# Layer normalisation rows moved from GpSimd and VectorE to ScalarE in a fused transformer kernel

## The chip, the cores and the metric

One core of one Trainium2 chip runs the whole kernel. The metric is the device time of one execution in microseconds (us). Engines: TensorE (PE, matrix products; PEld its weight loads), VectorE (DVE), ScalarE (ACT), GpSimd (POOL), SyncE (SP, issues the DMAs). The engines run their own instruction lists in order and wait for one another by semaphores.

## The reference

Eight residual steps on `x` of 16 x 128 tokens of width 128, float32. `g` are eight given gates:

```python
def _layernorm(x, axis=-1, eps=1e-05):
    m = jnp.mean(x, axis=axis, keepdims=True)
    v = jnp.var(x, axis=axis, keepdims=True)
    return (x - m) / jnp.sqrt(v + eps)

x = x + tanh(g_xattn[0]) * L0_xattn(layernorm(x), ctx)      # phase 0: causal linear attention
x = x + tanh(g_ffn[0])   * L0_ffn(layernorm(x), ...)        # phase 1: MoE, 8 experts of 256, top 2
x = x + tanh(g_xattn[1]) * L1_xattn(layernorm(x), ctx, ...) # phase 2: softmax attention, one head
x = x + tanh(g_ffn[1])   * L1_ffn(layernorm(x), ...)        # phase 3: MoE, 16 experts of 128 and a shared one
x = x + tanh(g_xattn[2]) * L2_xattn(layernorm(x), ctx, ...) # phase 4: 16 heads of 8
x = x + tanh(g_ffn[2])   * L2_ffn(layernorm(x), ...)        # phase 5: slots with a GRU
x = x + tanh(g_xattn[3]) * L3_xattn(layernorm(x), ctx, ...) # phase 6: 16 heads, half of them at half resolution
x = x + tanh(g_ffn[3])   * L3_ffn(layernorm(x), ...)        # phase 7: MoE, 32 experts of 64 and a shared one
```

Every expert computes `silu(x Wg) * (x Wu)`, times the token's routing weight, times `Wd`. Each step starts with the normalisation `(x - mean) * rstd` of each token's row; that is what the change moves.

## The kernel before

The tokens stay in SBUF as `X`, 128 tokens on the partitions, 16 tiles of 128 columns; four tiles are a group (512 columns). The work is laid out by hand, engine by engine, in three long stretches:

- `STREAMS[0]` runs phases 1 and 3 over the four groups each. Phase 2 (the "riding heads") rides on it: its steps for group g are inserted at fixed chunks behind group g's MoE result (table `RIDE`, `u` = first chunk of the next group + 12).
- the heads (phases 4 and 6, with phase 5 riding on them).
- `STREAMS[1]` runs phase 7.

A stream is a list of chunks; a chunk is 128 hidden units for 512 tokens. There are 16, 18 and 17 chunks to a group in phases 1, 3 and 7: 136 chunks in the first stream, 68 in the second. In chunk n TensorE makes the gate product (three matmuls, lines 855 to 857) and the up product (the same lines), then what is hooked to that chunk, then the down projection of chunk n-8 (`LAG`, line 930). ScalarE makes the SiLU (line 1058), VectorE the product of gate and up (line 1209), GpSimd the multiplication with the routing weight (line 1172, against a row that SP has stored and broadcast, `bcs`). The gate product of chunk n needs the bank that the SiLU of chunk n-2 has read.

The normalisation of a group has four steps: VectorE's `norm_stats` (statistics, mean `mv[:, :, 0]` and variance, and `var` = variance + eps, line 239), GpSimd's `power` (`rstd` = `var` to the power -0.5, line 1152), the application to four tiles, and TensorE's transpose (line 960). In the MoE streams the application stands on GpSimd (`apply` in `stream_pool`, line 1157): four tiles at once ahead of the stream's chunks for the second group, and for later groups one tile behind each of four chunks, two to five chunks behind `norm_stats`, eight chunks ahead of the transpose at the earliest. In the riding attention the statistics are VectorE's at chunk u, the power GpSimd's at u+1 (line 846), the application VectorE's at u+3 (line 815), the transpose TensorE's at u+4 (line 752). TensorE waits for `xhat_ready` or `ride_xhat`.

ScalarE's list in a chunk: the SiLU; the copy of the routing weights `w_row` (`turned_act`, line 903) in some chunks, which starts SP's store and broadcast of the weight rows; then hooks; then the ride's steps; then `weights_hi` (line 293), which splits the weights of phase 3.

Of the kernel before, what the change touches and what calls it, by code (L numbers as in the profile page):

```python
# [20 lines left out]
ALU = mybir.AluOpType  # L21
ACT = mybir.ActivationFunctionType
AX = mybir.AxisListType

P = 128
NB = 16
GB = 4
NG = NB // GB
# [32 lines left out]
LAST = NG * len(MAIN)  # L61
# [76 lines left out]
def build(nc, small_d, const_d, constb_d, x_d, ctx_d, mask_d, moe_d, out_d, wrow_d):  # L138
    with ExitStack() as ctx:
        def sb(name, shape, dt=F32):  # L140
            return ctx.enter_context(nc.sbuf_tensor(name, shape, dt))
# [9 lines left out]
        def sem(name):  # L151
            if name not in sems:
                sems[name] = ctx.enter_context(nc.semaphore(name))
            return sems[name]
# [38 lines left out]
        mv = sb("mv", [P, GB, 2])  # L193
        var = sb("var", [P, GB])
        rstd = sb("rstd", [P, GB])
        minus_half = sb("minus_half", [P, GB])
        spare = sb("spare", [P, 2])

# [24 lines left out]
        def token_tile(g, j):  # L223
            return X[:, bass.ds(g * TG + j * P, P)]
# [6 lines left out]
        def norm_stats(st, g):  # L231

            for j in range(GB):
                st.add(nc.vector.bn_stats(out=stats[:, j, :], in_=token_tile(g, j)))
            st.settle()
            for j in range(GB):
                st.add(nc.vector.bn_aggr(out=mv[:, j, :], in_=stats[:, j, :]))
            st.settle()
            nc.vector.tensor_scalar(var[:], mv[:, :, 1], LN_EPS, None, ALU.add).then_inc(sem("var_ready"), 1)

        def norm_apply(dve, g, s, h):
# [316 lines left out]
        x_hi = [x_hi0_r[:], area1.tile([P, TG], shared_r)]  # L558
        x_lo = [x_lo0_r[:], area1.tile([P, TG], shared_r)]
        k2, q2, v2, pr2, pn2, pt2, aq2, xr, xr_t = (area1.tile([P, TG]) for _ in range(9))  # L560
        mx2, nb2, rs2, ri2, var2, rstd2 = (sb(n, [P, GB]) for n in ("mx2", "nb2", "rs2", "ri2", "var2", "rstd2"))
        mv2 = sb("mv2", [P, GB, 2])
        R = B[5]
        SCALE2 = float(P) ** -0.5
# [120 lines left out]
        class Stream:  # L685
# [41 lines left out]

        RIDE = dict(
            pe={1: ("k",), 2: ("v",), 4: ("xt",), 5: ("q",), 6: ("score",), 10: ("turn",), 11: ("av",), 12: ("out",)},
            act={1: ("k",), 4: ("xt",), 5: ("q",), 7: ("exp",), 10: ("turn",)},  # L730
            dve={0: ("stats",), 2: ("v",), 3: ("apply",), 6: ("max",), 8: ("norm",), 11: ("add_q",), 12: ("update",)},
            pool={1: ("power",), 4: ("bias",)},
        )
        STREAMS = (Stream((1, 3), True), Stream((7,), False))
# [43 lines left out]
        def ride_act(act, g, what):  # L778
            if what == "k":
                act.wait_ge(sem("ride_k"), g + 1)  # L780
                nc.scalar.activation(k2, R[:], ACT.Identity, bias=bcols[:, 1:2]).then_inc(sem("ride_k_ready"), 1)
            elif what == "xt":
                act.wait_ge(sem("ride_xt"), g + 1)
                nc.scalar.copy(xr_t, R[:]).then_inc(sem("ride_xhat_t"), 1)
            elif what == "q":
                act.wait_ge(sem("ride_q"), g + 1)
                nc.scalar.activation(q2, R[:], ACT.Identity, bias=bcols[:, 0:1]).then_inc(sem("ride_q_ready"), 1)
            elif what == "exp":
                act.wait_ge(sem("ride_nb"), g + 1)
                for j in range(GB):  # L790
                    ins = nc.scalar.activation(pr2[:, tiles(j)], R[:, tiles(j)], ACT.Exp, bias=nb2[:, j:j + 1],
                                               scale=SCALE2, accum_out=rs2[:, j:j + 1])
                ins.then_inc(sem("ride_exp"), 1)
            else:
                act.wait_ge(sem("ride_turned"), g + 1)
                nc.scalar.copy(pt2, R[:]).then_inc(sem("ride_pt"), 1)

        def ride_dve(dve, st, g, what):
# [5 lines left out]
            if what == "stats":  # L804
# [3 lines left out]
                for j in range(GB):  # L808
                    st.add(v.bn_aggr(out=mv2[:, j, :], in_=stats[:, j, :]))
                st.settle()  # L810
                v.tensor_scalar(var2[:], mv2[:, :, 1], LN_EPS, None, ALU.add).then_inc(sem("ride_var"), 1)
            elif what == "apply":
                dve.wait_ge(sem("ride_rstd"), g + 1)
                for j in range(GB):
                    ins = v.tensor_scalar(xr[:, tiles(j)], token_tile(g, j), mv2[:, j, 0:1], rstd2[:, j:j + 1],
                                          ALU.subtract, ALU.mult)
                ins.then_inc(sem("ride_xhat"), 1)
            elif what == "v":
                dve.wait_ge(sem("ride_v"), g + 1)
                v.tensor_copy(v2, R[:]).then_inc(sem("ride_v_ready"), 1)  # L820
# [21 lines left out]
        def ride_pool(pool, g, what):  # L842
            gp = nc.gpsimd
            if what == "power":
                pool.wait_ge(sem("ride_var"), g + 1)
                gp.tensor_tensor(rstd2[:], var2[:], minus_half[:], ALU.pow).then_inc(sem("ride_rstd"), 1)
            else:
                pool.wait_ge(sem("ride_xhat"), g + 1)
                x = X[:, g * TG:(g + 1) * TG].rearrange("p (j d) -> p j d", j=GB)
                gp.tensor_tensor(x, x, bias2[:].unsqueeze(1).to_broadcast([P, GB, P]), ALU.add)\  # L850
                    .then_inc(sem("ride_biased"), 1)
# [196 lines left out]

        def stream_act(act, run):
            n0 = run.n0  # L1050
            for n, (G, i) in enumerate(run.chunks):
                p, g = run.groups[G]
                if i == LAG and G > 0:
# [5 lines left out]
                if (p, n) == (1, 1):  # L1059
                    turned_act(act, 1)  # L1060
                elif (p, n) == (7, 2):
                    heads_turned_act(act, 6, NG - 1)
                elif (p, n) == (7, 4):
                    result_act(act, 6, run.step(0) - 1)
                elif (p, n) == (7, 6):
                    turned_act(act, 7)
                H = run.hook("xt", n - 1)
                if H is not None and run.step(H) + 1 < LAST:
                    s = run.step(H) + 1
# [76 lines left out]
        def stream_pool(pool, run):  # L1146
# [3 lines left out]
            def power(s):  # L1150
                pool.wait_ge(sem("var_ready"), s + 1)
                gp.tensor_tensor(rstd[:], var[:], minus_half[:], ALU.pow).then_inc(sem("rstd_ready"), 1)

            def apply(s, js):
                pool.wait_ge(sem("rstd_ready"), s + 2)
                for j in js:
                    ins = gp.tensor_scalar(xhat[s % 2][:, j * P:(j + 1) * P], token_tile(s % NG, j),
                                           mv[:, j, 0:1], rstd[:, j:j + 1], ALU.subtract, ALU.mult)
                if GB - 1 in js:
                    ins.then_inc(sem("xhat_ready"), 1)  # L1160

            power(run.step(1))
            apply(run.step(1), range(GB))
            for n, (G, i) in enumerate(run.chunks):
                p, g = run.groups[G]
                m = MOE[p]
# [8 lines left out]
                H = run.hook("stats", n - 1)  # L1175
                if H is not None and run.step(H) + 2 < LAST:
                    power(run.step(H) + 2)
                for j in range(GB):
                    H = run.hook("stats", n - 2 - j)
                    if H is not None and run.step(H) + 2 < LAST:  # L1180
                        apply(run.step(H) + 2, (j,))
                for g, what in run.rides("pool", n):
                    ride_pool(pool, g, what)
                if run is STREAMS[0] and G + 1 == len(run.groups) and 11 <= i < 11 + HEAD_TILES:
# [64 lines left out]
        def tiles(j):  # L1249
            return slice(j * P, (j + 1) * P)  # L1250
# [944 lines left out]
```

## Time and profile before

| | |
|---|---|
| time, median of 3 runs | 892.06 us (890.34 to 894.78) |
| the profiled execution | 890.04 us, of which the span is 888.2 us |
| granted clock of TensorE, mean | 0.974 of full speed |
| PE busy | 831.8 us (94%) |
| PEld busy | 566.7 us (64%) |
| DVE busy | 518.2 us (58%) |
| ACT busy | 407.4 us (46%) |
| POOL busy | 471.9 us (53%) |

Busy times are the engines' recorded instructions. Matmuls are pipelined and their ends are modelled, so TensorE's share says where it stands still rather than how well it is used. The stretches of the span: up to about 28 us phase 0, to 382 us the first stream, to 712 us the heads, then the second stream.

### The profile page before, as it was taken

The page shows a single profiled execution, that of the slowest core. Times are in us where ns is not written, and L with a number is a line of the kernel's source. Part 1 is how long each engine was busy: PE and PEld are TensorE (multiplying, and loading weights), DVE is VectorE, ACT ScalarE, POOL GpSimd, SP SyncE. Part 2 cuts the span into 40 slices and gives each one's busy share as a digit, 9 for nine tenths or more (in the row PEclk, how much of TensorE's full clock was granted, in tenths as well). Part 3 has the DMA queues.
Part 4 walks back from the last instruction along what each step waited for, and adds up shares of the span by engine and source line. Part 5 has one row for each costly group of instructions (what it writes and reads, how often), then busy time and mean ns, then how long its engine had stood idle before and what let it go on. Part 6 is the DMA issues. An engine that isn't in the chain of part 4 may idle for free.

```text
span 888.2 us, 13578 instructions
## 1 busy us (share of the span) xinstructions
PE 831.8 (94%) x4427; PEld 566.7 (64%) x4427; DVE 518.2 (58%) x1444; ACT 407.4 (46%) x730; POOL 471.9 (53%) x449
## 2 busy tenths in 40 slices
PE   5999999998899999999998999897999988999998
PEld 4866676666566666666665656555566665666664
DVE  6866555684847474345565847585755567465431
ACT  2444362635344242336666556655555643424221
POOL 5685747475564656475544433353455329474553
PEclk9999999999999999999998979998999999999999
DMA  9202201114322233322431312221123015414241
GB/s 314 98 13 96 72 24 61 55 47 156 124 79 85 92 108 99 107 83 52 113 76 57 77 55 55 78 55 42 43 54 79 19 31 162 134 62 152 70 155 54
DMA packets 44726, 75.29 MB, mean 85 GB/s; under 512 B 8976, under 2 KB 9360, under 8 KB 44528
## 3 DMA queue, kind: packets, MB, share of 16 engines
q1 hardware_dynamic: 44512, 74.42, 27.4%
q8 instruction: 36, 0.59, 0.3%
q14 instruction: 34, 0.28, 0.1%
q10 hardware_dynamic: 144, 0.01, 0.0%
HBM read 56.11 MB, written 1.51 MB: 65 GB/s over the span
## 4 chain that ended last, share of the span: by engine, by line
PE 59%; DVE 6%; ACT 4%; issue 2%; POOL 0%; ACTq 0%; DVEq 0%; POOLq 0%
PE Y L930 12%; PE B L857 6%; PE B L855 6%; PE B L856 6%; PE B L1492 5%; PE B L1511 4%; PE B L1473 3%; PE B L1479 3%; PE B L1472 2%; PE T L1303 2%; PE Y L1364 1%; DVE mxh L1755 1%; DVE xhat L1739 1%; ACT shared L1373 1%; PE Y L1418 1%
## 5 line engine op out<-in xcount | busy, mean ns | idle before, releaser
L1172 POOL TENSOR_TENSOR shared<-shared,bcs 128x512 f32<-128x512 f32 x192 | 247.2, 1292 | 196.2 <-DVE shared L1209 176.4
L1209 DVE TENSOR_TENSOR shared<-shared,B 128x512 f32<-128x512 f32 x204 | 139.6, 687 | 207.1 <-PE B L857 160.8
L1058 ACT ACTIVATE shared<-B 128x512 f32<-128x512 f32 x204 | 121.5, 598 | 281.4 <-PE B L857 278.7
L930 PE MATMUL Y<-shared,down_lo 128*128 128x512 f32 x408 | 209.3, 599 | 0.0
L1699 POOL TENSOR_TENSOR shared_r<-shared_r,const 128x512 fp32r<-128x512 f32 (+1 forms) x128 | 117.4, 947 | 101.6 <-PE B L1473 80.4
L1755 DVE TENSOR_REDUCE mxh<-B 128x4 fp32r<-128x512 f32 (+1 forms) x128 | 79.1, 619 | 102.8 <-PE B L1473 102.4
L1635 ACT COPY shared<-B 128x512 f32<-128x512 f32 (+1 forms) x128 | 64.7, 505 | 76.3 <-PE B L1492 76.3
L1625 ACT ACTIVATE shared<-B 128x512 f32<-128x512 f32 (+1 forms) x128 | 69.6, 544 | 53.1 <-PE B L1479 51.9
L930 PEld LDWEIGHTS Y<-shared,down_lo 128*128 128x128 f32 x408 | 72.6, 190 | 21.1 <-issue 9.5
L855 PE MATMUL B<-shared_r,gate_hi 128*128 128x512 f32 x102 | 80.9, 793 | 0.0
L855 PE MATMUL B<-x_lo_r,gate_hi 128*128 128x512 f32 x102 | 77.4, 759 | 0.4 <-ACT shared L1058 0.4
L1473 PE MATMUL B<-shared_r 128*128 128x512 f32 (+1 forms) x128 | 69.7, 544 | 5.3 <-ACT shared L1625 5.3
L1492 PE MATMUL B<-const,shared 128*128 128x128 f32 x448 | 74.1, 284 | 0.0
L1492 PEld LDWEIGHTS B<-const,shared 128*128 128x128 f32 x448 | 55.8, 146 | 23.0 <-issue 13.4
L1479 PE MATMUL B<-mxh,minus_r 128*128 128x512 f32 (+1 forms) x128 | 48.9, 382 | 0.6 <-DVE mxh L1755 0.5
L1511 PE MATMUL B<-shared,vh 128*32 128x128 f32 x768 | 42.2, 293 | 0.0
L855 PE MATMUL B<-x_lo_r,up_hi 128*128 128x512 f32 x102 | 41.2, 404 | 0.0
L857 PE MATMUL B<-x_hi_r,gate_lo_r 128*128 128x512 f32 x102 | 41.1, 402 | 0.0
L856 PE MATMUL B<-x_hi_r,up_hi 128*128 128x512 f32 x102 | 41.0, 401 | 0.0
L856 PE MATMUL B<-x_hi_r,gate_hi 128*128 128x512 f32 x102 | 40.9, 401 | 0.0
L857 PE MATMUL B<-x_hi_r,up_lo_r 128*128 128x512 f32 x102 | 40.8, 400 | 0.0
L855 PE MATMUL B<-shared_r,up_hi 128*128 128x512 f32 x102 | 40.3, 395 | 0.0
(303 smaller groups left out, 1479.8 us busy)
## 6 DMA issues: line engine op xcount, KB each, us to landing
bcs<-wrow SPq DMA_DIRECT2D x96, 256.0 KB, 3.6
shared_r<-shared_r SPq DMA_DIRECT2D x256, 64.0 KB, 2.0
bcs<-wrow SPq DMA_DIRECT2D x128, 128.0 KB, 2.9
gate_lo<-in_moe SPq DMA_DIRECT2D x9, 256.0 KB, 5.3
up_lo<-in_moe SPq DMA_DIRECT2D x9, 256.0 KB, 5.7
down_lo<-in_moe SPq DMA_DIRECT2D x9, 256.0 KB, 3.7
small<-in_small SPq DMA_DIRECT2D x1, 1372.5 KB, 12.0
X<-in_x SPq DMA_DIRECT2D x4, 256.0 KB, 5.1
```

What stands on the lines that cost most here:

```text
L855: nc.tensor.matmul(out, w_hi[w][:, cols], lo, start=start, stop=False)
L856: nc.tensor.matmul(out, w_hi[w][:, cols], hi, start=False, stop=False)
L857: return nc.tensor.matmul(out, w_lo[w][:, cols], hi, start=False, stop=stop)
L930: nc.tensor.matmul(Y[:], w_raw[2][:, at:at + P], hid[(n0 + c) % HIDDEN], start=(i == 0), stop=(i == m["NC"] - 1))\
L1058: nc.scalar.activation(sg[(n0 + n) % ACTIVE], B[n % GATES][:], ACT.Silu).then_inc(sem("sg_ready"), 1)
L1172: gp.tensor_tensor(hid[(n0 + n) % HIDDEN], hid[(n0 + n) % HIDDEN], bcs[(PLACE.k0[p] + r // m["PER"]) % BROADCAST], ALU.mult)\
L1209: nc.vector.tensor_tensor(hid[(n0 + n) % HIDDEN], sg[(n0 + n) % ACTIVE], up[:], ALU.mult)\
L1473: mm(out, qh[a][:, cols], k_each[a % 2][:, :, cols], start=(p == 6), stop=True)\
L1492: ins = nc.tensor.transpose(PT[:, c], es[u % 2][:, c], ident)
L1511: ins = mm(PV[a % 2][VW * i:VW * (i + heads), j * w:(j + 1) * w], val, pt[u % 2][:, i // heads * w:(i // heads + 1) * w], start=True, stop ...
L1699: ins = nc.gpsimd.tensor_tensor(k_each[a % 2][:, i, cols], kh[a % 2][:, cols].bitcast(F32), K("rowmask")[:, i:i + 1].to_broadcast([P, TG * ...
L1755: v.tensor_reduce(mxh[n % 2][0:w, :], SC[n % 2][0:w, 0:4 * w].rearrange("p (i k) -> p i k", i=4), AX.X, ALU.max).then_inc(sem("max_ready"), 1)
```

## The change

The application of `rstd` and the mean becomes one ScalarE instruction to a tile, `Identity(rstd * x + offset)` with `offset = -mean * rstd`. VectorE's `norm_stats` (also where the heads call it) and the ride's statistics get one operation more, the negated mean; GpSimd's `power` in the streams and in the ride gets a 128x4 multiplication behind it, which waits for the power's own result. In the streams ScalarE takes two tiles behind the SiLU three chunks behind `norm_stats` and two in the next; for the second group two in chunks 3 and 4 (first stream) or 5 and 6 (second stream). There the w_row copy of chunk 6 stands ahead of the second pair. In the ride ScalarE takes all four at u+3. The heads and phases 0 and 5 keep their VectorE application.

```diff
@@ norm_stats
+            nc.vector.tensor_scalar(neg_mean[:], mv[:, :, 0], -1.0, None, ALU.mult)
             nc.vector.tensor_scalar(var[:], mv[:, :, 1], LN_EPS, None, ALU.add).then_inc(sem("var_ready"), 1)
@@ RIDE
-            act={1: ("k",), 4: ("xt",), 5: ("q",), 7: ("exp",), 10: ("turn",)},
-            dve={0: ("stats",), 2: ("v",), 3: ("apply",), 6: ("max",), 8: ("norm",), 11: ("add_q",), 12: ("update",)},
+            act={1: ("k",), 3: ("apply",), 4: ("xt",), 5: ("q",), 7: ("exp",), 10: ("turn",)},
+            dve={0: ("stats",), 2: ("v",), 6: ("max",), 8: ("norm",), 11: ("add_q",), 12: ("update",)},
@@ ride_act
+            elif what == "apply":
+                act.wait_ge(sem("ride_offset"), g + 1)
+                for j in range(GB):
+                    ins = nc.scalar.activation(xr[:, tiles(j)], token_tile(g, j), ACT.Identity,
+                                               bias=offset2[:, j:j + 1], scale=rstd2[:, j:j + 1])
+                ins.then_inc(sem("ride_xhat"), 1)
@@ ride_dve
+                v.tensor_scalar(neg_mean2[:], mv2[:, :, 0], -1.0, None, ALU.mult)
                 v.tensor_scalar(var2[:], mv2[:, :, 1], LN_EPS, None, ALU.add).then_inc(sem("ride_var"), 1)
-            elif what == "apply":
-                dve.wait_ge(sem("ride_rstd"), g + 1)
-                for j in range(GB):
-                    ins = v.tensor_scalar(xr[:, tiles(j)], token_tile(g, j), mv2[:, j, 0:1], rstd2[:, j:j + 1],
-                                          ALU.subtract, ALU.mult)
-                ins.then_inc(sem("ride_xhat"), 1)
@@ ride_pool
                 gp.tensor_tensor(rstd2[:], var2[:], minus_half[:], ALU.pow).then_inc(sem("ride_rstd"), 1)
+                pool.wait_ge(sem("ride_rstd"), g + 1)
+                gp.tensor_tensor(offset2[:], neg_mean2[:], rstd2[:], ALU.mult).then_inc(sem("ride_offset"), 1)
@@ stream_act
+            def apply(s, js):
+                act.wait_ge(sem(f"offset_ready{n0}"), s - run.step(0))
+                for j in js:
+                    ins = nc.scalar.activation(xhat[s % 2][:, j * P:(j + 1) * P], token_tile(s % NG, j), ACT.Identity,
+                                               bias=offset[:, j:j + 1], scale=rstd[:, j:j + 1])
+                if GB - 1 in js:
+                    ins.then_inc(sem("xhat_ready"), 1)
...
+                if n in (5, 6) if p == 7 else n in (3, 4):
+                    apply(run.step(1), (0, 1) if n in (5, 3) else (2, 3))
+                for late in (3, 4):
+                    H = run.hook("stats", n - late)
+                    if H is not None and run.step(H) + 2 < LAST:
+                        apply(run.step(H) + 2, (0, 1) if late == 3 else (2, 3))
@@ stream_pool
                 gp.tensor_tensor(rstd[:], var[:], minus_half[:], ALU.pow).then_inc(sem("rstd_ready"), 1)
-
-            def apply(s, js):
                 pool.wait_ge(sem("rstd_ready"), s + 2)
-                for j in js:
-                    ins = gp.tensor_scalar(xhat[s % 2][:, j * P:(j + 1) * P], token_tile(s % NG, j),
-                                           mv[:, j, 0:1], rstd[:, j:j + 1], ALU.subtract, ALU.mult)
-                if GB - 1 in js:
-                    ins.then_inc(sem("xhat_ready"), 1)
+                gp.tensor_tensor(offset[:], neg_mean[:], rstd[:], ALU.mult).then_inc(sem(f"offset_ready{run.n0}"), 1)
 
             power(run.step(1))
-            apply(run.step(1), range(GB))
...
-                for j in range(GB):
-                    H = run.hook("stats", n - 2 - j)
-                    if H is not None and run.step(H) + 2 < LAST:
-                        apply(run.step(H) + 2, (j,))
```

## Rows read from the trace of the kernel before

**Rows 1.** Windows by stage: length, busy time of each engine (instructions), TensorE's clock, DMA.
```profile
core 0: us, PE busy (x) PEld busy (x) DVE busy (x) ACT busy (x) POOL busy (x), PEclk, DMA share, GB/s
28.00:382.00 354.00, 343.42 (x1416) 237.21 (x1415) 213.14 (x583) 148.07 (x253) 213.46 (x181) 0.99 0.25 83
382.00:712.00 330.00, 306.17 (x2291) 201.54 (x2290) 197.72 (x513) 194.11 (x373) 149.60 (x160) 0.96 0.24 61
```
**Rows 2.** Waits: engine and line, whom for; us in total, times, longest.
```profile
PE B L752 <- DVE shared L815: 5.4, 4, 3.7
...
PE B L775 <- DVE shared L834: 4.2, 3, 2.6
...
PE T L954 <- DVE comb L613: 3.2, 1, 3.2
...
PE T L960 <- POOL xhat L1157: 2.0, 1, 2.0
```
**Rows 3.** Groups by line: the tiles of the two applications; busy us, mean ns, idle before.
```profile
L1157 POOL TENSOR_SCALAR xhat<-X,mv,rstd 128x128 f32<-128x128 f32 x44 | 36.0, 819 | 0.2
...
L815 DVE TENSOR_SCALAR shared<-X,mv,rstd 128x128 f32<-128x128 f32 x16 | 11.2, 765 | 0.2 <-POOL rstd L846 0.2
```
**Rows 4.** Timeline of TensorE, third ride: start us, us, what, idle before.
```profile
198.23 0.40 PE L857 MATMUL B<-x_hi_r,up_lo_r 128*128 128x512 f32 x1
202.35 0.63 PE L752 MATMUL B<-const,shared 128*128 128x128 f32 x4 [3.72 <-DVE shared L815]
```
**Rows 5.** Timeline of VectorE, same stretch.
```profile
197.39 4.82 DVE L815 TENSOR_SCALAR shared<-X,mv,rstd 128x128 f32<-128x128 f32 x4 [0.23 <-POOL rstd L846]
```
**Rows 6.** Timeline of ScalarE, same stretch.
```profile
195.73 0.60 ACT L1058 ACTIVATE shared<-B 128x512 f32<-128x512 f32 x1 [2.37 <-PE B L857]
196.23 0.56 ACT L903 COPY w_row<-T 16x512 f32<-16x512 f32 x1
196.69 0.72 ACT L293 CAST up_hi<-up_lo 128x640 fp32r<-128x640 f32 x1
197.96 0.60 ACT L1058 ACTIVATE shared<-B 128x512 f32<-128x512 f32 x1 [0.55 <-PE B L857]
```
**Rows 7.** Timeline of GpSimd, same stretch.
```profile
196.33 1.03 POOL L846 TENSOR_TENSOR rstd<-var,minus_half 128x4 f32<-128x4 f32 x1
```
**Rows 8.** Groups by line and form on ScalarE, columns as in rows 3.
```profile
L1058 ACT ACTIVATE shared<-B 128x512 f32<-128x512 f32 x204 | 121.5, 598 | 281.4 <-PE B L857 278.7 <-DVE shared L1209 2.1
...
L283 ACT ACTIVATE ysb<-Y,ybias,tgate 128x512 f32<-128x512 f32 x20 | 15.6, 782 | 18.7 <-PE Y L930 18.7
...
L1635 ACT COPY shared<-B 128x128 f32<-128x128 f32 x32 | 8.5, 265 | 22.6 <-PE B L1492 22.6
```
**Rows 9.** Window behind the third ride's wait.
```profile
203.20:206.60 3.40, 3.40 (x8) 2.24 (x7) 0.00 (x0) 1.00 (x2) 1.86 (x2) 0.50 0.99 348
```
**Rows 10.** Timeline of ScalarE, start of the last MoE phase.
```profile
723.70 0.60 ACT L1058 ACTIVATE shared<-B 128x512 f32<-128x512 f32 x1
...
726.02 0.56 ACT L903 COPY w_row<-T 32x512 f32<-32x512 f32 x1
```
**Rows 11.** Timeline of GpSimd, same stretch.
```profile
725.25 1.01 POOL L1152 TENSOR_TENSOR rstd<-var,minus_half 128x4 f32<-128x4 f32 x1 [27.74 <-DVE var L239]
...
732.07 6.40 POOL L1172 TENSOR_TENSOR shared<-shared,bcs 128x512 f32<-128x512 f32 x5 [2.58 <-DMA bcs<-wrow]
```
**Rows 12.** Timeline of TensorE, same stretch.
```profile
729.63 0.63 PE L960 MATMUL T<-const,xhat 128*128 128x128 f32 x4 [2.03 <-POOL xhat L1157]
...
734.55 1.10 PE L930 MATMUL Y<-shared,down_lo 128*128 128x512 f32 x2
```
**Rows 13.** Groups by line and form on GpSimd, columns as in rows 3.
```profile
L1699 POOL TENSOR_TENSOR shared_r<-shared_r,const 128x512 fp32r<-128x512 f32 x96 | 98.5, 1056 | 76.2 <-PE B L1473 55.1 <-DMA shared_r<-shared_r 20.6 <-PE Y L930 0.5
...
L1699 POOL TENSOR_TENSOR shared_r<-shared_r,const 128x256 fp32r<-128x256 f32 x32 | 18.9, 622 | 25.4 <-PE B L1473 25.3
```
**Rows 14.** Timeline of VectorE, start of the last MoE phase.
```profile
725.00 0.17 DVE L239 TENSOR_SCALAR var<-mv 128x4 f32<-128x4 f32 x1
725.08 0.69 DVE L1209 TENSOR_TENSOR shared<-shared,B 128x512 f32<-128x512 f32 x1
```
**Rows 15.** Window in the heads.
```profile
472.90:479.70 6.80, 6.80 (x38) 5.04 (x37) 3.88 (x17) 2.26 (x5) 1.01 (x1) 0.50 0.10 30
```

More of the change, by code:

```diff
@@ L195, in build @@
         rstd = sb("rstd", [P, GB])
+        neg_mean = sb("neg_mean", [P, GB])
+        offset = sb("offset", [P, GB])
         minus_half = sb("minus_half", [P, GB])
@@ L560, in build @@
         k2, q2, v2, pr2, pn2, pt2, aq2, xr, xr_t = (area1.tile([P, TG]) for _ in range(9))
-        mx2, nb2, rs2, ri2, var2, rstd2 = (sb(n, [P, GB]) for n in ("mx2", "nb2", "rs2", "ri2", "var2", "rstd2"))
+        mx2, nb2, rs2, ri2, var2, rstd2, neg_mean2, offset2 = (
+            sb(n, [P, GB]) for n in ("mx2", "nb2", "rs2", "ri2", "var2", "rstd2", "neg_mean2", "offset2"))
         mv2 = sb("mv2", [P, GB, 2])
```

## The prediction

> **What bounds the kernel now.** I read the windows by stage first. TensorE's matmul rows are busy for 343.4 of 354.0 us in the first two MoE phases with the second attention riding on them, and for 306.2 of 330.0 us in the heads [rows 1]. ScalarE, VectorE and GpSimd have room in both; ScalarE, which receives the work, stands at 148.1 of 354.0 us in the first. So an instruction taken from GpSimd or VectorE, or given to ScalarE, counts only where TensorE waits for it. The waits come next. ScalarE's SiLUs wait for TensorE, 278.7 us in all [rows 8]. The reader is to see in [rows 2] that TensorE waits for what the change touches in two places: 5.4 us in four times on the riding rows (VectorE line 815), 3.7 us of it in one, and 2.0 us once on the MoE rows (GpSimd line 1157, start of the last phase). The other two of [rows 2] are waits that the change may lengthen or shorten: for a route's weights (3.2 us, last phase) and for the ride's sum with q (4.2 us).
>
> **What is removed.** GpSimd loses 44 tiles of 819 ns, 36.0 us; VectorE loses 16 of 765 ns, 11.2 us of recorded busy time [rows 3]. GpSimd's gain I cost at nothing: eight chunks lie between a weighting and its down projection, and GpSimd was busy only 213.5 of 354.0 us. What is worth something is the riding wait.
>
> **The riding rows.** The large wait is the third ride. TensorE's last product before the transpose is issued at 198.23, so at its cadence of 0.23 us it could turn the rows at 198.47; it starts at 202.35 [rows 4]. VectorE's four tiles take from 197.39 to 202.21, 4.82 us, because they stand beside a busy GpSimd [rows 5]. After the change ScalarE does them behind its SiLU at 195.73 and the w_row copy at 196.23; the next instruction was issued at 196.69 [rows 6]. The offset must be there: GpSimd's power starts at 196.33 in the trace [rows 7], behind three tiles that fall away (2.4 us), so it would start near 194.0, end near 195.0, and the multiplication follows.
>
> The copy with a scale and an offset from a column each is not in the trace at 128 columns. From below, a plain copy of 128x128 is 265 ns; from above, the scaled and offset copy of 128x512 is 782 ns, which no narrowing will exceed. The same 512 columns as SiLU without columns take 598 ns, so the two columns cost 184 ns, and 265 + 184 = 449 ns is my estimate [rows 8]. Neighbours overlap by 0.10 us (0.60 us at 195.73, next at 196.23), so four take about 1.5 us: 196.69 to 198.2, ahead of 198.47. With 782 ns they end at about 199.5 and leave 1.1 us of wait; with 265 ns they end at 197.5. I take 449 ns: nothing is left of the 3.7 us. The other three rides (1.7 us together) have the same distance, one chunk, between the SiLU and the transpose, and no w_row copy there: their waits go too. Sum: -5.4 us. What is late next in each is TensorE itself; the SiLU issued at 197.96 moves to about 199, weights_hi of the same chunk with it, and the gate product two chunks on still has a bank.
>
> The Trainium skill speaks against the choice of engine: "ScalarE: Activation LUTs", section "Rules for kernel authors", sends additions and multiplications to VectorE. By that rule alone the rides would gain nothing, and the sum below would be a loss of 1.6 us; the 4.82 us of [rows 5] for four tiles decides against it. "SBUF — State Buffer", section "SBUF: two separate sides", says why: VectorE's fast modes and GpSimd hold one pair of ports exclusively, ScalarE has its own.
>
> **The clock.** From 203.2 to 206.6, right behind the 3.7 us wait, the granted clock is 0.50, so 1.2 instead of 2.4 GHz [rows 9]. If the wait goes, TensorE has no gap ahead of it, and 3.4 us at half speed give back 1.7 us. From both sides: 0, if the clock falls anyway, to 1.7. I take 1.7.
>
> **The last MoE phase.** Here the change adds a wait on ScalarE. Its SiLU of chunk 5 is issued at 723.70 and the w_row copy of chunk 6 at 726.02 [rows 10]; GpSimd's power starts at 725.25 and takes 1.01 us, and the first weighting starts at 732.07 when its broadcast row has landed [rows 11]; TensorE takes the transpose at 729.63 and the down projection that needs that weighting at 734.55 [rows 12]. After: the added multiplication of 128x4 on GpSimd. The line through 1056 ns at 512 columns and 622 ns at 256 [rows 13] meets 4 columns at about 0.2 us; the upper bound is the power of the same shape, 1.01 us. I take 0.2, being the same operation. So the offset is ready near 726.7, two tiles end at 727.5, SiLU 6 and w_row queue behind them and w_row starts at 727.9, 1.9 us late. SP stores and broadcasts it 1.9 us late, the first weighting ends at 735.2 instead of 733.35. The rows themselves are ready at about 729.2, 0.5 us before 729.63, so the down projection would come at 734.1 and waits to 735.2. Net: +0.7 us, where the 2.0 us wait alone would promise a gain of 2. Bounds: -0.5 (if the weighting still came in time) to +1.5 (multiplication 1.01 us). The second wait of ScalarE in this phase, behind GpSimd again at chunk 13, is covered: TensorE stands there 3.2 us for VectorE's route in any case.
>
> **VectorE's added negation.** Each of the 20 normalisations and four rides gets one more 128x4 operation. The twin beside it takes 0.17 us and the next follows it after 0.08 us [rows 14], so about 0.1 us each, from 0.08 up to 1.0 where GpSimd holds the ports (then the twin waits that much less). In the MoE phases this is hidden, but for 0.1 us ahead of the route in the last phase and 0.1 us in the first attention, where TensorE waits for VectorE. In the heads eight such operations precede a maximum on which TensorE's shift depends: +0.7 us with nothing to hide it, 0 to 1.4 (eight at 0.17). ScalarE's 44 MoE tiles, 0.35 us each in pairs, fall into its idle time; a late pair has about a chunk, 2.6 us (354.0 us over 136 chunks), before a gate product misses its bank.
>
> **Sum** against the profiled execution (span 888.2, time 890.04): -5.4 - 1.7 + 0.7 + 0.7 + 0.2 = -5.5 us, so 884.5. The median of the runs shown, 892.06, is 2.0 us above that execution; the forecast for a median is 892.06 - 5.5 = 886.6 us. Half a per cent, about what a measurement of this kernel can tell from no change, is 4.5 us.
>
> **Rivals.**
> A. *The copies are long.* At 782 ns a ride takes 2.8 us on ScalarE: the third keeps 1.1 us of its wait, the others about all of theirs. -2.6 - 1.7 + 1.6 = -2.7, or -1.0 if the clock falls all the same: about 890. For it: no row shows this form from SBUF. Against it: every ScalarE row shrinks with its columns [rows 8].
> B. *The wait moves on.* In the third ride the time won is lost at the sum with q, where TensorE already waits 2.6 us for VectorE ([rows 2], 4.2 us in all), if ScalarE's stretch of exponentials, weights and table loads before it sets the time. Then 3.7 and 1.7 are lost again: -1.7 + 1.6 = 0, so 892. Against it: that stretch is fed by the ride itself and would start earlier too.
> C. *The freed ports pay.* With 36 us of GpSimd gone, VectorE's small operations stop waiting, and the route's 3.2 us and the sum's 4.2 us shrink by half: -5.5 - 3.7 = -9.2, so 883. Against it: most of what holds the ports is the weighting, which stays.
> D. *Slower: the clock in the heads.* TensorE stands still for 23.8 of the heads' 330.0 us [rows 1], and behind one of these waits, from 472.9 to 479.7, the clock is 0.50 [rows 15], at a price of 3.4 us. The mean there is 0.96 [rows 1], so most waits don't do this. If 0.1 us more on VectorE before the others makes it fall three times more, that is +10.2 - 5.5 = +4.7: 896.8. It decides from the second such fall on. Against it: the same shift could spare one.
> E. *The change does nothing*: TensorE isn't held by the rows at all, and the waits are the profile's. Against it stands 3.7 us without a matmul; this is in B.
>
> **Chances.** Forecast 0.54 (its own range 884 to 889), A 0.14, B and E 0.11, C 0.13, D 0.08. Faster by over 0.5% (under 887.6): three quarters of the forecast and C, 0.54. Within: the rest of it, A, B, 0.38. Slower: 0.08. Range for 8 in 10: from 881 (C) to 892.5 (A and B inside).
>
> **What would show it.** Right: no wait of line 752's transposes for the rows, full clock behind the third; w_row in the last phase about 1.9 us later after chunk 5 and a wait of TensorE at the first weighted down projection; ScalarE tiles near 0.45 us; a GpSimd multiplication near 0.2 us. Wrong: a wait for the offset at a ride, tiles over 0.6 us, a longer wait at the sum with q, or a heads stage over 331 us.

## The result and the profile after

The changed kernel takes 887.83 us (median of 22 runs, 884.75 to 892.31), the kernel before beside it 892.39 us (22 runs, 886.60 to 895.56). The ratio is 0.9955, with a 95% interval of 0.9939 to 0.9970: 4.0 us faster, 2.7 to 5.4. The forecast was 886.6 us and -5.5 us. A second measurement later (12 runs) gave 0.9971 (0.9951 to 0.9992), -2.6 us. So the sign is settled; for the size the two measurements say 4.0 and 2.6 us, and their intervals together reach from 0.7 to 5.4.

The profiled execution of after takes 889.53 us (span 887.7), that of before took 890.04 (span 888.2): 0.5 us apart, although the medians are 4.6 us apart. Reading the two profiles against each other as they are would give the wrong answer; stages have to be compared, and over several executions. First the windows of after (columns as in [rows 1]; the third is a stretch inside the last MoE phase):

```profile
28.00:382.00 354.00, 348.78 (x1438) 242.01 (x1438) 204.51 (x581) 167.69 (x303) 194.80 (x165) 0.99 0.27 85
382.00:712.00 330.00, 304.87 (x2284) 200.28 (x2284) 199.34 (x539) 195.49 (x374) 145.28 (x156) 0.96 0.23 59
747.40:754.20 6.80, 3.37 (x8) 1.99 (x9) 4.28 (x17) 0.09 (x1) 3.76 (x3) 0.50 0.01 4
```

In the first stretch TensorE is busy 5.4 us longer than in [rows 1]: the waits of the rides are gone. Work has moved as meant: ScalarE 148.1 to 167.7 us, GpSimd 213.5 to 194.8, VectorE 213.1 to 204.5. The third window lies around TensorE's wait for the route's weights: 6.8 us at a granted clock of 0.50 (1.2 GHz). Behind the same wait the first profile of before has 3.4 us of it:

```profile
752.80:756.20 3.40, 3.40 (x9) 2.31 (x8) 0.16 (x1) 1.05 (x2) 3.40 (x4) 0.50 0.00 0
```

The waits of TensorE that answer to [rows 2] (engine and line, whom for; us in total, times, longest):

```profile
PE T L961 <- DVE comb L617: 4.7, 1, 4.7
...
PE B L779 <- DVE shared L839: 4.1, 3, 2.7
...
PE T L967 <- ACT xhat L1062: 1.8, 1, 1.8
PE B L862 <- DVE shared L1220: 1.3, 2, 0.8
...
PE Y L937 <- POOL shared L1187: 0.7, 1, 0.7
```

The 5.4 us for the ride's rows have no row any more. The sum with q has kept its wait (4.2 to 4.1 us). The last MoE phase has lost 0.2 us at its rows (2.0 to 1.8), but gained 0.7 at a down projection, 1.3 at two up products and 1.5 at the route's weights (3.2 to 4.7).

The third ride, first TensorE (start us, us, what; a wait would stand in brackets), then ScalarE, then GpSimd:

```profile
199.00 0.40 PE L864 MATMUL B<-x_hi_r,up_lo_r 128*128 128x512 f32 x1
199.24 0.63 PE L756 MATMUL B<-const,shared 128*128 128x128 f32 x4
```
```profile
196.49 0.60 ACT L1074 ACTIVATE shared<-B 128x512 f32<-128x512 f32 x1 [2.38 <-PE B L864]
196.98 0.56 ACT L910 COPY w_row<-T 16x512 f32<-16x512 f32 x1
197.44 1.65 ACT L789 ACTIVATE shared<-X,offset,rstd 128x128 f32<-128x128 f32 x4
```
```profile
195.75 1.01 POOL L851 TENSOR_TENSOR rstd<-var,minus_half 128x4 f32<-128x4 f32 x1
196.84 0.20 POOL L853 TENSOR_TENSOR offset<-neg_mean,rstd 128x4 f32<-128x4 f32 x1
```

The transposes follow the last product after 0.24 us, with no bracket where [rows 4] has 3.72. ScalarE's four tiles take 1.65 us, where VectorE's took 4.82 [rows 5]; the offset is ready at 197.04, 0.4 us ahead of them; they end at 199.09, 0.15 us ahead of TensorE. GpSimd's power stands 0.74 us ahead of ScalarE's SiLU, where the forecast had it 1.7 us ahead (194.0 against 195.73), so the offset came in time with less to spare than forecast. Over all rides and MoE rows (groups by line and form, columns as in rows 3):

```profile
L1062 ACT ACTIVATE xhat<-X,offset,rstd 128x128 f32<-128x128 f32 x44 | 19.1, 483 | 10.6 <-POOL offset L1176 10.4
L789 ACT ACTIVATE shared<-X,offset,rstd 128x128 f32<-128x128 f32 x16 | 6.6, 481 | 0.0
L241 DVE TENSOR_SCALAR neg_mean<-mv 128x4 f32<-128x4 f32 x20 | 4.2, 210 | 0.7
L1176 POOL TENSOR_TENSOR offset<-neg_mean,rstd 128x4 f32<-128x4 f32 x11 | 2.2, 203 | 0.9
```

The start of the last MoE phase, on ScalarE, on TensorE (instructions that waited), on GpSimd and on VectorE:

```profile
718.45 0.60 ACT L1074 ACTIVATE shared<-B 128x512 f32<-128x512 f32 x1
721.41 0.88 ACT L1062 ACTIVATE xhat<-X,offset,rstd 128x128 f32<-128x128 f32 x2 [2.36 <-POOL offset L1176]
722.20 0.57 ACT L1074 ACTIVATE shared<-B 128x512 f32<-128x512 f32 x1
722.68 0.56 ACT L910 COPY w_row<-T 32x512 f32<-32x512 f32 x1
```
```profile
724.16 0.63 PE L967 MATMUL T<-const,xhat 128*128 128x128 f32 x4 [1.82 <-ACT xhat L1062]
729.99 1.12 PE L937 MATMUL Y<-shared,down_lo 128*128 128x512 f32 x2 [0.73 <-POOL shared L1187]
741.84 0.50 PE L862 MATMUL B<-x_lo_r,up_hi 128*128 128x512 f32 x1 [0.53 <-DVE shared L1220]
745.13 0.50 PE L862 MATMUL B<-x_lo_r,up_hi 128*128 128x512 f32 x1 [0.77 <-DVE shared L1220]
750.83 1.01 PE L961 MATMUL T<-const,comb 128*32 128x128 f32 x4 [4.74 <-DVE comb L617]
```
```profile
732.29 11.31 POOL L1187 TENSOR_TENSOR shared<-shared,bcs 128x512 f32<-128x512 f32 x9 [1.13 <-DMA bcs<-wrow]
```
```profile
734.07 0.89 DVE L647 TENSOR_TENSOR s<-sig,small 128x128 f32<-128x128 f32 x1 [0.77 <-ACT sig L897]
735.00 3.69 DVE L652 TENSOR_TENSOR pair<-s 128x96 f32<-128x96 f32 x3
```

The w_row copy stands 4.23 us behind chunk 5's SiLU, where [rows 10] has 2.32: 1.91 us late. Nine weightings of GpSimd then run without a gap from 732.29 to 743.60, and the first steps of VectorE's route, the sum `s` and three pair sums, lie beside them; the pair sums take 3.69 us. In the trace of before they took 1.60 us:

```profile
738.93 1.60 DVE L648 TENSOR_TENSOR pair<-s 128x96 f32<-128x96 f32 x3
```

The route (from the first sum `s` to the end of the combined weights) takes 16.6 us after and took 13.2 in the first profile of before. What that means is read from the experiments.

### The profile page after: what moved, and what is told of

It reads as the page before. It is cut to its first block, busy times and chain, and to the rows that moved or that the text cites. A ratio compares the mean times of both kernels' runs of the same rounds, so it can differ in the third digit from the quotient of the medians.

```text
span 887.7 us, 13617 instructions
## 1 busy us (share of the span) xinstructions
PE 832.9 (94%) x4427; PEld 566.6 (64%) x4427; DVE 511.2 (58%) x1452; ACT 430.5 (48%) x790; POOL 440.1 (50%) x420
## 4 chain that ended last, share of the span: by engine, by line
PE 79%; DVE 10%; ACT 4%; issue 3%; DMA 1%; POOL 1%; SPq 1%; ACTq 0%; DVEq 0%; POOLq 0%
PE Y L937 18%; PE B L863 9%; PE B L864 9%; PE B L862 9%; PE B L1503 5%; PE B L1522 4%; PE B L1484 3%; PE B L1490 3%; PE B L1483 2%; PE T L1314 2%; PE Y L1375 1%; DVE shared L1220 1%; DVE mxh L1766 1%; DVE pair L652 1%; DMA down_lo<-in_moe 1%
## 5 line engine op out<-in xcount | busy, mean ns | idle before, releaser
L864 PE MATMUL B<-shared_r,up_lo_r 128*128 128x512 f32 x102 | 40.3, 395 | 0.0
```

The source lines that it names most:

```text
L864: return nc.tensor.matmul(out, w_lo[w][:, cols], hi, start=False, stop=stop)
```

## The experiments

For all executions I cut the span at the up products of certain chunks (0 to 135 in the first stream, 136 to 203 in the second) and compared stretches. "Half clock" is the time inside at a granted clock of 0.50. The last stretch opens with a wait for the end of the heads, of 0 to 2.0 us, that goes with the execution and not with the kernel (2.0 and 0.7 in the two profiles of before).

| us | chunks 27-81 (the four ride waits) | heads (135-136), half clock in it | chunks 136-153 (last phase) | span |
|---|---|---|---|---|
| before | 163.5 | 321.5, 23.9 | 46.9 | 888.2 |
| before again | 160.3 | 324.2, 33.8 | 50.3 | 890.5 |
| before, w_row late | 163.3 | 321.7, 27.3 | 49.6 | 893.4 |
| rides only | 156.8 | 323.7, 33.7 | 50.4 | 889.4 |
| MoE only | 161.9 | 323.4, 28.8 | 49.1 | 892.3 |
| third ride back | 158.3 | 325.1, 33.4 | 50.1 | 892.1 |
| after | 156.1 | 321.8, 27.3 | 50.1 | 887.7 |
| after again | 156.1 | 323.6, 29.2 | 51.4 | 888.4 |
| after, third profile | 156.1 | 318.9, 20.5 | 49.8 | 884.4 |
| w_row first | 156.1 | 324.4, 33.7 | 46.4 | 883.6 |
| best | 156.1 | 323.1, 28.7 | 45.2 | 882.6 |
| best, second profile | 157.4 | 320.3, 23.9 | 49.0 | 885.8 |
| statistics later | 156.0 | 324.0, 33.7 | 46.5 | 885.7 |
| small weighting | 157.4 | 324.5, 32.6 | 40.2 | 881.0 |

**One half of the change each.**

```diff
# rides only: after, with GpSimd's tiles in the MoE streams
-            nc.vector.tensor_scalar(neg_mean[:], mv[:, :, 0], -1.0, None, ALU.mult)    # norm_stats
-                    apply(...)                  # stream_act
+            apply(run.step(1), range(GB))       # stream_pool, and one tile behind each of four chunks
...
# MoE only: after, with VectorE's tiles in the rides
-            act={1: ("k",), 3: ("apply",), 4: ("xt",), ...
+            dve={0: ("stats",), 2: ("v",), 3: ("apply",), ...
...
```

> The riding attention is changed as in the change, the MoE rows stay on GpSimd. Theory (the rides give 7.1 us, the last MoE phase takes back 4.7 us because the routing weights leave ScalarE late): faster than the whole change, 892.4 - 7 = about 885, ratio to before 0.992; the three waits of the transposes on line 815 gone, the last phase as before. Rival (the whole gain of 4.0 us is the rides, and the last phase's loss in the one profile is chance): 888, ratio 0.9955, as the whole change.

> The MoE rows are changed as in the change, the ride stays on VectorE. Theory: a loss, 0.7 us in the heads and 2 to 5 us in the last MoE phase, ratio 1.003 to 1.006, about 896; the third ride's wait may shrink a little as GpSimd is less busy. Rival (chance): 892.4, ratio 1.000.

Rides only: 888.52 us, ratio 0.9955 (0.9927 to 0.9984). MoE only: 893.33 us, 0.9991 (0.9968 to 1.0014). The rides alone bring the whole measured gain; the MoE part alone brings none that can be told from zero. In the trace the halves are not quite apart: with GpSimd's MoE tiles still ahead of the ride's power, the offset of rides only comes late for the third ride, and a wait is left there (TensorE, then ScalarE):

```profile
198.89 0.30 PE L755 MATMUL B<-const,shared 128*128 128x128 f32 x1 [0.77 <-ACT shared L788]
```
```profile
197.09 1.65 ACT L788 ACTIVATE shared<-X,offset,rstd 128x128 f32<-128x128 f32 x4 [0.84 <-POOL offset L852]
```

In MoE only the third ride still waits for VectorE's tiles (TensorE), and the clock falls to half behind it:

```profile
201.25 0.63 PE L756 MATMUL B<-const,shared 128*128 128x128 f32 x4 [1.94 <-DVE shared L825]
```
```profile
202.50:205.90 3.40, 3.40 (x11) 2.57 (x10) 0.37 (x1) 0.60 (x2) 1.46 (x1) 0.50 1.02 300
```

That is 1.9 us, where [rows 4] has 3.7. And rides only, whose last phase is that of before, has the long last phase (50.4 us) all the same.

**The late copy by itself, and the copy put first.**

```diff
# before, w_row late
-                elif (p, n) == (7, 6):
+                elif (p, n) == (7, 7):
                     turned_act(act, 7)
# after, w_row first
-                if n in (5, 6) if p == 7 else n in (3, 4):
-                    apply(run.step(1), (0, 1) if n in (5, 3) else (2, 3))
+                if n == 6 if p == 7 else n in (3, 4):
+                    apply(run.step(1), range(GB) if p == 7 else (0, 1) if n == 3 else (2, 3))
```

> The kernel before, with one edit: the copy of the routing weights at the start of the last MoE phase stands behind the SiLU of chunk 7 in place of chunk 6, about 1.4 us later. Nothing else moves. Theory (a late copy bunches GpSimd's weightings beside VectorE's route, and VectorE is held at the ports): 1.5 to 4 us slower, about 895, ratio 1.002 to 1.005, VectorE's route from its first sum to the combined weights longer than the 13.2 us of before. Rival (the copy's delay costs only the wait at the first weighted down projection, 733.35 + 1.4 against 734.55): 0.2 us, ratio 1.000, route 13.2 us.

> The whole change, but in the last MoE phase ScalarE takes all four tiles of the second group in chunk 6, behind the copy of the routing weights, in place of two in chunk 5 ahead of it. Theory: the copy is back at its old place, the transposed rows come no later than before; 4 to 5 us faster than the change, about 883.5, ratio to before 0.990; no wait of the first weighted down projection. Rival (the last phase's loss comes from something else, VectorE's added operations or the place of ScalarE's tiles): 888, ratio 0.9955.

Late in the kernel before: 895.00 us, 1.0016 (0.9992 to 1.0040): +1.4 us, not told apart from nothing; the route takes 16.1 us in its profile. First in the changed kernel: 886.16 us over 6 runs, 0.9917 (0.9886 to 0.9949). The intervals of this and of the change (0.9939 to 0.9970) overlap; the profile has a last phase of 46.4 us against 50.1, a route of 14.7 us, and no wait at the first weighted down projection.

**The third ride alone put back, and the kernel before once more.**

```diff
# third ride back: VectorE's tiles for group 2, ScalarE's for the others
+                                    if what == "apply" and (engine == "dve") != (g == 2):
+                                        continue
```

> The whole change, but the third ride's tiles are back on VectorE. Theory (that one wait is the largest term: 3.7 us, and the half clock behind it 1.7 us): 5 us slower than the change, 892.5, ratio to before 1.000; the wait of line 752's transposes for VectorE is there again once, and the granted clock falls to half behind it. Second theory (GpSimd freed of the MoE tiles leaves the ports, so VectorE's tiles are shorter than 4.82 us): wait under 2 us, no half clock, 889. Rival (the won time is lost again further on): as the change, 0.9955.

> The kernel before, profiled once more. Theory A (the route of the last phase depends on how GpSimd's weightings happen to lie, whatever the kernel): VectorE's route can be 13 to 17 us here too, and the stretch of chunks 144 to 153 between 27 and 32 us. Theory B (the change lengthens it, by the late copy of the routing weights): 13.2 us and 27 us as in the first profile. The wait of the third ride is 3.7 us by both.

Third ride back: 893.14 us, 0.9976 (0.9956 to 0.9995), against 0.9955 and 0.9971 for the change. So 0.5 to 2 us of the gain are lost by these ratios, with overlapping intervals, and chunks 27 to 81 are 2.1 us longer in the profile; the 5.4 that the wait and the clock of the first profile promised are not seen. TensorE in this kernel, and the window of [rows 9] in it:

```profile
200.28 0.63 PE L758 MATMUL B<-const,shared 128*128 128x128 f32 x4 [2.05 <-DVE shared L828]
```
```profile
203.20:206.60 3.40, 3.40 (x15) 2.17 (x14) 0.69 (x1) 1.23 (x3) 0.00 (x0) 1.00 1.02 365
```

The kernel before, profiled again (one run, 892.27 us), TensorE and the same window:

```profile
200.12 0.63 PE L752 MATMUL B<-const,shared 128*128 128x128 f32 x4 [2.24 <-DVE shared L815]
...
747.69 0.50 PE L855 MATMUL B<-x_lo_r,up_hi 128*128 128x512 f32 x1 [1.03 <-DVE shared L1209]
753.41 1.01 PE L954 MATMUL T<-const,comb 128*32 128x128 f32 x4 [4.76 <-DVE comb L613]
```
```profile
203.20:206.60 3.40, 3.40 (x15) 2.17 (x13) 0.57 (x1) 1.41 (x3) 0.95 (x1) 1.00 1.02 359
```

The code is that of [rows 4] and [rows 9], the wait is 2.2 us instead of 3.7, and the clock behind it is full. The wait at the route's weights, 3.2 us in [rows 2], is 4.8 here, and an up product waits for VectorE: what I had first laid to the change behind the down projection stands in the kernel before too. Of the five profiles with the old third ride (before twice, w_row late, MoE only, third ride back) the wait was 3.7 in two and 1.9 to 2.2 in three; half clock followed in the two and in MoE only, so it doesn't go with the length of the wait alone.

The difference between the two profiles of before is one tile. VectorE's fourth, and GpSimd beside it, in the first profile, then GpSimd in the second:

```profile
199.31 2.90 DVE L815 TENSOR_SCALAR shared<-X,mv,rstd 128x128 f32<-128x128 f32 x1
```
```profile
199.37 1.26 POOL L1172 TENSOR_TENSOR shared<-shared,bcs 128x512 f32<-128x512 f32 x1
200.59 1.53 POOL L299 TENSOR_TENSOR gate_lo_r<-gate_lo,gate_hi 128x640 fp32r<-128x640 f32 x1
```
```profile
198.62 1.26 POOL L1172 TENSOR_TENSOR shared<-shared,bcs 128x512 f32<-128x512 f32 x1
```

In the first the tile ends with the second of two GpSimd instructions; in the second it took 1.41 us, to 199.97, and ends with one. VectorE's tile by itself takes a quarter of that, as four in phase 0 show, with no more beside them on GpSimd than a 128x4 power:

```profile
8.45 1.11 DVE L364 TENSOR_SCALAR shared<-X,mv,rstd 128x128 f32<-128x128 f32 x4
```

**GpSimd's weightings as the cause of the long route.**

```diff
+                    cols = slice(0, 4 if p == 7 and n < 12 else TG)
-                    gp.tensor_tensor(hid[...], hid[...], bcs[...], ALU.mult)
+                    gp.tensor_tensor(hid[...][:, cols], hid[...][:, cols], bcs[...][:, cols], ALU.mult)
```

> The whole change, but GpSimd's weightings of the first eleven weighted chunks of the last MoE phase touch 4 of their 512 columns, so the rest of the hidden units goes unweighted: this part of the computation is left out. Theory (VectorE's route is long because GpSimd's weightings hold the ports beside it): the route from its first sum to the combined weights falls from 16.6 us to about 11, each of its pair sums to 0.2 us; TensorE's wait at the turn from 4.9 to under 1 us, no half clock behind it, 5 to 6 us faster than the change, about 882, ratio 0.989. Rival (the route is long for its own waits, for ScalarE or TensorE): unchanged route, ratio 0.9955.

879.98 us, 0.9832 (0.9806 to 0.9858): 11 us under the change by the ratios, twice what was expected. In the profile chunks 136 to 153 are 9.9 us shorter, with TensorE's waits there down from 10.8 to 2.5 us and half clock from 6.8 to 1.6 us. GpSimd's first small weighting, VectorE's pair sums, and TensorE at the route's weights:

```profile
730.46 0.20 POOL L1188 TENSOR_TENSOR shared<-shared,bcs 128x4 f32<-128x4 f32 x1 [6.94 <-DMA bcs<-wrow]
```
```profile
735.63 0.52 DVE L652 TENSOR_TENSOR pair<-s 128x96 f32<-128x96 f32 x3
```
```profile
745.72 0.60 PE L961 MATMUL T<-const,comb 128*32 128x128 f32 x4 [0.23 <-DVE comb L617]
```

Three sums take 0.52 us in place of 3.69, the route 10.3 in place of 16.6, and the wait of 4.74 is 0.23. The route is made long by GpSimd's weightings beside it. The Trainium skill, "SBUF — State Buffer", section "SBUF: two separate sides", says that a VectorE instruction with two SBUF inputs and a GpSimd instruction that reads SBUF hold the shared ports exclusively, for a whole instruction. The trace agrees: in the change, beside full weightings of about 1.26 us each, each of the three pair sums takes 1.21 to 1.34 us, as long as one weighting.

**The version that beats both, and an attempt to better it.** Best is "w_row first" with the negated mean computed only where the offset is used, so not in the heads. "Statistics later" moves the third group's statistics in the last phase from chunk 10 to chunk 13, out of the route.

```diff
# best, on top of w_row first; offset_too is True where the streams call norm_stats
-            nc.vector.tensor_scalar(neg_mean[:], mv[:, :, 0], -1.0, None, ALU.mult)
+            if offset_too:
+                nc.vector.tensor_scalar(neg_mean[:], mv[:, :, 0], -1.0, None, ALU.mult)
# statistics later, on top of best
-                        self.at["stats", self.first[G] + NC - 7] = G
+                        self.at["stats", self.first[G] + (13 if (p, g) == (7, 0) else NC - 7)] = G
```

> The copy of the routing weights first, as in e4, and the negated mean only in the normalisations whose offset is used (11 of 20: not in phase 0 and the heads). Theory by the prediction's price of the negation: 0.8 us faster than e4, ratio to before 0.9908. Rival (the negation costs nothing, since the twin behind it would have waited as long): as e4, 0.9917. The difference is below what the interval resolves; the waits of TensorE's shift for VectorE's maximum tell more.

> e6, and in the last MoE phase the statistics of the third group stand behind the second group's route (chunk 13 in place of chunk 10). Theory (VectorE's route for the second group is what TensorE stands still for at the turn of its weights): the route from its first sum to the combined weights is about 2 us shorter, TensorE's wait likewise, 2 us faster than e6, ratio 0.988 to 0.989, and 1.7 us more if the half clock behind the wait goes. Rival (the wait has another cause, or the time won is lost at the transpose of the third group): as e6.

Best: 885.70 us, 0.9893 (0.9869 to 0.9917), 6 runs; the interval overlaps that of w_row first, so what the negation costs isn't told by it. Statistics later: 886.21 us, 0.9900 (0.9877 to 0.9923): nothing gained. VectorE's route was 14.85 us there against 14.64, though the statistics had left it: a copy and a product of the route now met the weightings. Two lines of VectorE in best, then the same two in statistics later:

```profile
737.58 0.24 DVE L596 COPY grep<-m 128x16 f32<-128x16 f32 x1
...
740.43 0.32 DVE L667 TENSOR_TENSOR ms<-s,gm 128x128 f32<-128x128 f32 x1
```
```profile
737.02 1.22 DVE L596 COPY grep<-m 128x16 f32<-128x16 f32 x1
...
740.83 1.36 DVE L667 TENSOR_TENSOR ms<-s,gm 128x128 f32<-128x128 f32 x1
```

In this pair of profiles what left the route didn't shorten it: in statistics later six weightings of GpSimd ran without a gap from 735.67 to 743.33, over the copy and the product.

**The change again, and best beside it on one chip.**

> The kernel after, profiled once more. By both theories the rides' waits are gone again. Theory A: the route may be shorter than 16.6 us. Theory B: 16 to 17 us.

> The change itself once more, on the same chip as the version with the routing weights' copy ahead of the rows. Theory (what the rides lost, less what the last phase gives back for its first broadcast): ratio to the kernel before between 0.994 and 0.997, a route of VectorE over 16 us in the last MoE phase. Rival (the 0.9955 was the luck of its chip): a ratio over 0.998.

> All four tiles behind the routing weights' copy, the negated mean only where it is used, beside the change on one chip. Theory (the early broadcast lets VectorE's route stand in the gaps of GpSimd's weightings): 0.987 to 0.992, so 3 to 6 us faster than the change in the same call, with a route under 15 us. Rival (the difference between the calls was the chip's): a ratio equal to the change's within 0.002.

One run of the change again: 890.20 us, long route (18.3 us), late copy and all. Beside each other, 12 runs each: the change 889.27 us, 0.9971 (0.9951 to 0.9992), a hair outside what was expected; best 885.91 us, 0.9925 (0.9903 to 0.9948), 3.4 us faster than the change. But its route was not under 15 us this time. GpSimd and VectorE in this second profile of best:

```profile
731.12 10.01 POOL L1188 TENSOR_TENSOR shared<-shared,bcs 128x512 f32<-128x512 f32 x8 [1.05 <-DMA bcs<-wrow]
```
```profile
732.59 3.68 DVE L653 TENSOR_TENSOR pair<-s 128x96 f32<-128x96 f32 x3
```

So the early copy doesn't force the short route. Over four profiles with the copy first the last phase takes 45.2 to 49.0 us, mean 46.8; over three with the last phase of before (before twice, rides only) 46.9 to 50.4, mean 49.2; over five with the change's (after three times, MoE only, third ride back) 49.1 to 51.4, mean 50.1. Of the 3.4 us the two profiles show 1.6 in waits: best waits 0.83 us for its first rows and not at all at the first weighted down projection, the change 1.79 and 0.62. The rest is not shown. Best also leaves the negated mean out of the heads, and no run parts the two at this resolution. The route may add to it, by how the weightings, which begin and end earlier, lie beside it: it was short in three of four profiles with the copy first (14.6 to 14.9 us), in one of three with the last phase of before (13.2) and in none of five with the change's (16.6 to 18.3).

## Why the prediction came out as it did

The direction and the cause were right, and the time of 887.83 us lies in the range; the size was 1.5 us too good by the first measurement and 2.9 by the second. The terms one by one, with the means of the table:

- **The rides' waits, -5.4: the cause right, the size taken from one execution, -4.9 on the mean.** All four waits are gone, and nothing took their place: no wait for an offset, and rival B fell with the sum with q still at 4.1 us. The copies took 481 to 483 ns where 449 was the estimate and four take 1.65 us instead of 1.5; the margin ahead of TensorE was 0.15 us instead of 0.27, and that of the offset ahead of ScalarE 0.4 us. So rival A (782 ns) fell as well. The Trainium skill, "ScalarE: Activation LUTs", section "What ACT_TABLE_LOAD costs", gives 186 ns + 0.833 ns a column + 93 ns for each column operand: an estimate of 479 ns for this form, and the trace agrees. Its section "Rules for kernel authors", which would keep such work on VectorE, gives way here to 1.65 us against 4.82 for the same four tiles; it holds where VectorE is undisturbed, with 1.11 us for four.
- **The clock behind the third ride, -1.7: mis-sized, the step that failed; -0.9 on the mean.** The half clock of [rows 9] was there in three of five profiles, the wait of 3.7 us in two. The two terms together: chunks 27 to 81 lose 5.8 us on the mean (162.2 over the four profiles with all old rides, 156.4 over the nine with all new ones), 7.3 against the first profile and 4.2 against the second, where these two terms gave 7.1. The half clock inside is 3.4 or 6.8 us in every profile, 6.0 on the mean of the four and 4.2 of the nine; half of the 1.8 between them, 0.9, is what it makes of the 5.8, and the waits make 4.9. Putting the third ride back lengthened the stretch by 2.1 us, not 5.4.
- **The last MoE phase, +0.7: right to the down projection, and short behind it.** Copy 1.9 us late, rows hardly earlier (1.8 us of wait left), 0.73 us at the first weighted down projection: as forecast. What was wrong is the sentence that ScalarE's second wait is covered because "TensorE stands there 3.2 us for VectorE's route in any case". That wait isn't given: it was 4.7 after, and two up products waited for VectorE before it. I first took this for a cost of the late copy (4.7 us in what was expected of rides only); the kernel before profiled again has it too. On the mean the change's last phase is 0.9 us longer, so the size held, but that is luck: the profiles of one kind differ by 2.3 and 3.5 us among themselves, and the half clock inside is 3.4 us in one and 10.7 in another.
- **VectorE's negation in the heads, +0.7: not settled.** Its mean is 210 ns [0.08 to 1.0 was the bound]. The heads take 318.9 to 325.1 us from one execution to the next, with 20.5 to 33.8 us of half clock, whether the negation is there (seven profiles, mean 323.1) or not (seven, 322.6). Rival D, a heads stage longer by 10 us, is not seen, and a term of 0.7 can't be. Nor can the +0.2 of the sum be read in any stretch.
- **Not in the sum: +1.0.** Chunks 81 to 135 and 153 to the end are 0.4 to 0.6 and 0.5 us longer in every profile with the change or a half of it, and equal to 0.03 us in the three without. TensorE's waits there are the same (see the last section).

So -5.8 + 0.9 + 1.0 = -3.9, beside a term in the heads and one ahead of chunk 27 (91.7 to 94.9 us from one execution to the next, with the change or without) that can't be read; measured -4.0 and -2.6. That it meets the first so closely is luck. Rival C, the freed ports, fell: the sum's wait stayed at 4.1 us, and the route's was 4.7, against 3.2 and 4.8 in the two profiles of before; the weightings stayed beside it. The largest error was one of method: each wait was priced at what a single execution showed, and that execution had the third ride's wait in its long form and the last phase in its short one. The first made the forecast 1.3 us too good; the second cancelled out in the mean.

## What to carry to other kernels

A wait in one profile is a sample: profile the kernel before a second time before pricing a wait or the half clock behind it, and compare stretches between fixed instructions rather than spans. Small vector operations on a critical route are priced by what GpSimd does beside them, so look for the gaps of GpSimd's stream and for who sets its start; a copy that starts a broadcast is better put ahead of an instruction that may wait for another engine. Moving short scaled copies to a ScalarE with room is worth it only where an engine waits for the rows: here in the rides, where VectorE's were held beside a busy GpSimd, not in the MoE stream.

## What the runs showed of the hardware that was not expected

- A VectorE operation of 0.2 to 0.3 us can take 1.2 to 1.4 us beside a 128x512 multiplication of GpSimd, whether it combines two tiles (1.36) or copies 16 columns (1.22). It need not: in best the same copy took 0.24 us at 737.58, inside five such multiplications in a row (734.04 to 740.46). Shrinking eleven multiplications to 4 columns took about 10 us from the chunks 136 to 153.
- The same program has its half clock in other places from one execution to the next: 38.3 to 48.2 us of it in three profiles of the change, 20.5 to 29.2 of them in the heads.
- The 54 chunks from 81 to 135 take 133.90 to 133.91 us in all three profiles of the old code (also with w_row late) and 134.34 to 134.48 in every kernel with the change or a part of it, at full clock and with the same 0.65 to 0.67 us of waits. A chunk with nothing hooked to it goes from 2.23 to 2.25 us to 2.24 to 2.27. Chunks 153 to the end go from 130.04 to 130.07 us to 130.54 to 130.58. What it comes from was not tried: the kernels differ in the lists of all engines and in where later tiles lie in memory.
